# Two one-row transfers in place of one two-row transfer for the softmax maxima of a fused attention kernel

## The chip, the cores and the metric

One core of a Trainium2 chip runs the kernel. The metric is the device time of the kernel in microseconds (us), median of several runs. Data in the arrays is float32 except where a mask or a bias part is bfloat16.

## The reference

16 sequences of 128 tokens by 128 features go through three attention layers with 16 heads of 8 features each:

```python
x = L0(x, ctx)      # two attentions and a feed-forward
#   z  = mha(x, x, causal, masked);   x1 = layernorm(x + z)
#   z  = mha(x1, context, masked);    x2 = layernorm(x1 + z)
#   z  = relu(x2 @ fc1.T + b) @ fc2.T + b;  x3 = layernorm(x2 + z)
x = L1(x, ctx)      # attention of x3 on ctx with biases, output projection
#   out = layernorm(attend(x3, ctx) @ Wo.T + bo + x3)
```

In the masked layers, keys past a length that is counted from the first row of scores get minus infinity; the softmax is over the keys, scaled by 1/sqrt(8).

## The kernel before, in words

**Units.** One unit is one layer of one sequence: 3 layers (SELF, CROSS, OUTER) by 16 sequences are 48 units, in the hand-written order `ORDER` (line 47 on; 0 to 10 mostly SELF and CROSS, then nine rounds SELF, CROSS, OUTER, then four CROSS and one OUTER mixed, then five OUTER). Every engine has its own instruction stream in which it runs `step(u)` for u from -3 to 48; a step works on several units at once: the attention of u, the scores of u+1, the front (transposes and projections) of u+2 and u+3, and the tail of u-1 and u-2. All engines work in order; semaphores tie them together.

**Two products of the same scores.** `packed[:, slot]` holds Q (index 0) and K (index 1) of a unit with four heads (one per block of 32 partitions) in each of four quads; `spread[:, slot]` holds the same data laid out block-diagonally, so that one 128x128 by 128x512 matmul gives the scores of four heads. `score` (L406) gives them with the query on the partitions, for the row maxima. `attend` (L431) gives them transposed, for the exponentials. Extra rows of the operands add terms: row 24 and 25 of `spread[..., 0, ...]` (`NEGMAX_ROW`) carry the negated maxima as a high and a low part, row `SLEN_ROW` of `spread[..., 1, ...]` and row `TLEN_ROW` on of `packed[..., 1, ...]` carry the length mask. There are three slots, `slot_of(u)` is u modulo 3.

**The path of the maxima.** VectorE reduces each of the four score banks (`maxima`, L681), splits the result into two parts (L691, L694: `negmax_parts`), TensorE transposes them (`transpose_negmax`, L419), ScalarE copies the transposed 32x128 tile to `negmax_T` (L567), and SyncE issues the transfer to `spread` (`put_negmax`, L1030): rows 0 to 15 of `negmax_T` (128 values each, one head each) become row 24, rows 16 to 31 become row 25. It counts on `negmax_done[slot]`. `attend(u, 0)` waits for that count.

**SyncE's queue.** All transfers are issued by SyncE in program order. Its step is:

```python
            def step(u):
                put_spread(plus(u, AHEAD - 1))
                put_negmax(plus(u, 1))
                put_length(plus(u, AHEAD - 1), 0)
                put_length(plus(u, AHEAD - 1), 1)
                store(plus(u, -2))
```

`put_spread` waits for the packed Q and K of u+2 and issues four transfers (L1044). `put_length` (L1058) issues, behind the maxima of unit u+1, the length rows of u+2: for a SELF or CROSS unit two transfers, `spread` row from `len_mask` (16 rows of 128 values to one row of 2048) and `packed` rows (16 rows to 4 partitions of 4 by 128); for an OUTER unit only the first, from a tile of zeros `no_mask`. They count on `len_done[slot]`. `store` (L1065) writes a finished sequence.

**TensorE's order.** Its step begins with

```python
                attend(u, 0)
                score(ahead, 0)
                take_high_q(last_front)
                attend(u, 1)
                score(ahead, 1)
```

where `ahead` is u+1. `attend(u, 0)` waits for `negmax_done` of u; `score(ahead, 0)` (L398 to 401) waits for `spread_done` and `len_done` of u+1; `take_high_q` (L372) waits for ScalarE's `high_q` (L583). Behind them come the other quads, then the transposes, the products of the probabilities with V (L449), `transpose_negmax(u+1)`, and the projections of the fronts (L361). ScalarE's stream begins with `exponentials(u, 0)` and `pack_q` (L595, which reads what `take_high_q` left), VectorE's with `maxima(u+1, 0)`, behind the last step's layernorm pieces and `split_k` (L707, L709).

Of the kernel before, what the change touches and what calls it, by code (L numbers as in the profile page):

```python
# [1 line left out]

# [3 lines left out]
F32 = mybir.dt.float32  # L35
# [6 lines left out]
B, S, D, H = 16, 128, 128, 16  # L42
# [8 lines left out]
NEGMAX_ROW, SLEN_ROW, TLEN_ROW = DATA, DATA + 2, DATA + 3  # L51
# [34 lines left out]
def layer_of(unit):  # L86
    return ORDER[unit][0]


def sequence_of(unit):  # L90
    return ORDER[unit][1]


def slot_of(unit):
    return unit % SLOTS
# [12 lines left out]
def plus(unit, n):  # L108
    return unit + n


def exists(unit):
    return 0 <= unit < UNITS
# [18 lines left out]
def xattn_kernel(nc, x, ctx_in, weights, rows, qk_bias, fc1_bias, out):  # L132
    with ExitStack() as stack:
        def sb(name, shape, dt=F32):
            return stack.enter_context(nc.sbuf_tensor(name, shape, dt))
# [7 lines left out]
        def event(name, per, step=1, slot=None):  # L143
            if isinstance(per, int):
                per = {l: per for l in range(LAYERS)}
            return Event(sem(name), per, step, slot)

        def slot_events(name, per):
            return [event(f"{name}{i}", per, 16, i) for i in range(SLOTS)]
# [40 lines left out]
        spread = sb("spread", [128, SLOTS, 2, BLOCKS, QUADS, S], F32R)  # L190
# [10 lines left out]
        negmax_T = sb("negmax_T", [2 * H, S], F32R)  # L201
# [53 lines left out]
        ctx_loaded = [sem(f"ctx_loaded{g}") for g in range(len(LOADS) - 1)]  # L255
        out_stored = sem("out_stored")
        spread_done = slot_events("spread_done", BLOCKS)
        negmax_done = slot_events("negmax_done", 1)
        len_done = slot_events("len_done", {SELF: 2, CROSS: 2, OUTER: 1})

        x_T_done = event("x_T_done", 1)
# [761 lines left out]
        @block.sync  # L1023
        def _(sp):
            def put_negmax(u):
                if not exists(u):
                    return
                i = slot_of(u)
                sp.wait_ge(negmax_T_ready.sem, negmax_T_ready(u))
                sp.dma_start(spread[NEGMAX_ROW:NEGMAX_ROW + 2, i, 0, :, :, :].rearrange("p j q s -> p (j q) s").bitcast(F32),  # L1030
                             negmax_T[:, :].bitcast(F32)).then_inc(negmax_done[i].sem, 16)

            def put_spread(f):

                if not exists(f):
                    return
                i = slot_of(f)
                sp.wait_ge(packed_q.sem, packed_q(f))
                sp.wait_ge(packed_k.sem, packed_k(f))
                if f < SLOTS:  # L1040
                    sp.wait_ge(zeroed[i], 2)
                for j in range(BLOCKS):
                    at = slice(ROWS * j, ROWS * j + DATA)
                    sp.dma_start(spread[at, i, :, j, :, :].bitcast(F32),  # L1044
                                 packed[at, i, :, :, :].bitcast(F32)).then_inc(spread_done[i].sem, 16)

            def put_length(f, part):
                if not exists(f) or (layer_of(f) == OUTER and part == 1):
                    return
                i = slot_of(f)  # L1050
                src = no_mask[:, :] if layer_of(f) == OUTER else len_mask[:, i, :]
                if layer_of(f) != OUTER:
                    sp.wait_ge(len_chain.sem, len_chain(f))
                if part == 0:
                    dst = spread[SLEN_ROW:SLEN_ROW + 1, i, 1, :, :, :].rearrange("p j q s -> p (j q) s")
                else:
                    dst = packed[TLEN_ROW:TLEN_ROW + BLOCKS, i, 1, :, :]
                sp.dma_start(dst.bitcast(F32), src.bitcast(F32)).then_inc(len_done[i].sem, 16)  # L1058

            def store(w):  # L1060
                if not exists(w) or layer_of(w) != OUTER:
                    return
                m = sequence_of(w)
                sp.wait_ge(y_ready.sem, y_ready(w))
                sp.dma_start(out[m, :, :], y_out[:, m, :]).then_inc(out_stored, 16)  # L1065

            def load(dst, src, loaded, g):
                at = slice(LOADS[g], LOADS[g + 1])
                sp.dma_start(dst[:, at, :], src[at, :, :].rearrange("m s d -> s m d")).then_inc(loaded[g], 16)
# [8 lines that stand above are left out]
            sp.dma_start(w_sb[:, 0:LAYERS, :], weights[:, 0:LAYERS, :]).then_inc(weights_in, 16)  # L1078
            load(x_in, x, x_loaded, 0)
            load(x_in, x, x_loaded, 1)  # L1080
            sp.dma_start(qk_bias_sb[:, :, :, :], qk_bias).then_inc(rows_in, 16)
            sp.dma_start(fc1_bias_sb[:, :], fc1_bias).then_inc(rows_in, 16)
            sp.dma_start(w_sb[:, LAYERS:N_WEIGHTS, :], weights[:, LAYERS:N_WEIGHTS, :]).then_inc(weights_in_2, 16)
            sp.dma_start(rows_sb[:, :, :], rows.unsqueeze(0).broadcast_to([128, N_ROWS, D])).then_inc(rows_in, 16)
            load(x_in, x, x_loaded, 2)
            load(ctx, ctx_in, ctx_loaded, 0)
            load(ctx, ctx_in, ctx_loaded, 1)
            load(x_in, x, x_loaded, 3)
            step(1 - AHEAD)
            load(ctx, ctx_in, ctx_loaded, 2)  # L1090
            load(x_in, x, x_loaded, 4)
            step(2 - AHEAD)
            load(ctx, ctx_in, ctx_loaded, 3)
            load(ctx, ctx_in, ctx_loaded, 4)
            step(3 - AHEAD)
            sp.wait_ge(bias_chain, 2 * BIAS_PARTS)
            sp.wait_ge(pool_zeros, 10)
            for part in range(BIAS_PARTS):
                sp.dma_start(bias_parts[QUADS * part:QUADS * part + QUADS, :, :],
                             bias_split[:, part, :, :]).then_inc(bias_in, 16)  # L1100
            for n in range(4 - AHEAD, UNITS + 2):
                step(n)
            sp.wait_ge(out_stored, 16 * B)
# [34 lines left out]
```

## Time and profile before

| | us |
|---|---|
| median of 3 runs | 446.06 (442.49 to 446.37) |
| profiled execution, first to last instruction | 449.3 |
| TensorE busy | 385.4 |
| VectorE busy | 339.0 |
| ScalarE busy | 264.1 |
| GpSimd busy | 75.6 |

The page gives no total for the profiled execution besides its span of 449.3; the span is 0.7% above the median of the runs (the first and last instruction of a run lie inside its time, so what lies around the span is small against the scatter between executions). The granted clock of TensorE was at its upper level for nearly the whole span (mean 0.976). Times of the timeline are counted from the span's start.

### The profile page before, as it was taken

What the parts mean: (1) busy time and instruction counts of PE and PEld (TensorE: products, weight loads), DVE (VectorE), ACT (ScalarE), POOL (GpSimd) and SP (SyncE); (2) the same over time, 40 slices, a digit from 0 to 9 for tenths busy, and PEclk for the clock granted to TensorE, in tenths of its full rate; (3) what the DMA queues carried; (4) which work ended last, traced back from release to release, by engine and by line L of the source; (5) the groups of instructions that cost most, each with busy time, mean ns of one, the idle gap of its engine ahead of it and who ended that gap; (6) DMA issues with size and microseconds to landing.
All of it is one profiled execution on the core that took longest, in us unless ns stands there. A gap on an engine that the chain in (4) does not pass through costs nothing.

```text
span 449.3 us, 10752 instructions
## 1 busy us (share of the span) xinstructions
PE 385.4 (86%) x3464; PEld 282.7 (63%) x3480; DVE 339.0 (75%) x1196; ACT 264.1 (59%) x602; POOL 75.6 (17%) x167
## 2 busy tenths in 40 slices
PE   4368989989898998989989898989999898998864
PEld 3244756766676666766767576666667676776642
DVE  7863778878878877786957878777878878777643
ACT  1235556566567666666656656756757666657532
POOL 8710010011112011111101111111202112111121
PEclk9998999999999999999989999999999999999966
DMA  6125211322311322321321232232231222221300
GB/s 193 35 67 134 46 40 42 65 50 43 71 43 39 72 50 45 65 58 40 67 52 42 50 67 50 46 63 53 47 72 42 60 63 46 57 64 40 65 24 18
DMA packets 22550, 25.66 MB, mean 57 GB/s; under 512 B 3924, under 2 KB 13024, under 8 KB 22496
## 3 DMA queue, kind: packets, MB, share of 16 engines
q1 hardware_dynamic: 22496, 24.99, 25.0%
q8 instruction: 28, 0.46, 0.4%
q14 instruction: 26, 0.21, 0.2%
HBM read 3.61 MB, written 1.05 MB: 10 GB/s over the span
## 4 chain that ended last, share of the span: by engine, by line
PE 44%; DMA 14%; DVE 14%; issue 13%; SPq 9%; ACT 5%; POOL 0%; POOLq 0%; DVEq 0%; ACTq 0%
DMA spread<-negmax_T 13%; SPq L1044 9%; PE attend L431 8%; PE score L406 7%; PE o_bank L449 6%; PE k_bank L361 5%; PE q_bank L361 3%; DVE negmax L681 3%; PE score L409 3%; PE q_bank L372 3%; PE attend L434 2%; PE attend L419 2%; ACT high_q L583 1%; DVE x L757 1%; DVE scaled L752 1%
## 5 line engine op out<-in xcount | busy, mean ns | idle before, releaser
L681 DVE TENSOR_REDUCE negmax<-score 128x4 f32<-128x512 f32 x192 | 129.5, 689 | 42.6 <-PE score L409 23.2
L540 ACT ACTIVATE probs<-attend 128x512 f32<-128x512 f32 x192 | 110.9, 596 | 24.0 <-PE attend L431 12.0
L431 PE MATMUL attend<-spread,packed 128*128 128x512 f32 x192 | 90.6, 474 | 19.0 <-DMA spread<-negmax_T 15.8
L406 PE MATMUL score<-spread,packed 128*128 128x512 f32 x192 | 92.9, 484 | 13.8 <-issue 11.7
L361 PE MATMUL k_bank<-xc_T,w_packed 128*128 128x128 f32 x384 | 53.9, 285 | 9.7 <-DVE junk L720 8.3
L431 PEld LDWEIGHTS attend<-spread,packed 128*128 128x128 f32 x192 | 37.5, 196 | 38.2 <-DMA spread<-negmax_T 21.8
L406 PEld LDWEIGHTS score<-spread,packed 128*128 128x128 f32 x192 | 37.6, 196 | 32.4 <-issue 18.3
L575 ACT ACTIVATE high_k<-k_bank,flags 128x512 fp32r<-128x512 f32 x48 | 33.0, 688 | 40.7 <-PE k_bank L361 40.7
L361 PEld LDWEIGHTS k_bank<-xc_T,w_packed 128*128 128x128 f32 x384 | 49.5, 197 | 9.8 <-issue 8.5
L449 PE MATMUL o_bank<-probs,v_aug 128*32 128x128 f32 x1536 | 53.3, 281 | 0.0
L361 PE MATMUL q_bank<-xc_T,w_packed 128*128 128x128 f32 x384 | 52.2, 280 | 0.3
L583 ACT ACTIVATE high_q<-q_bank,flags 128x512 fp32r<-128x512 f32 x48 | 33.0, 687 | 32.6 <-PE q_bank L361 32.6
L361 PEld LDWEIGHTS q_bank<-xc_T,w_packed 128*128 128x128 f32 x384 | 49.3, 197 | 1.2 <-issue 0.8
L449 PEld LDWEIGHTS o_bank<-probs,v_aug 128*32 128x32 f32 x1536 | 40.1, 112 | 7.4 <-issue 3.9
L567 ACT CAST negmax_T<-attend 32x128 fp32r<-32x128 f32 x48 | 12.2, 254 | 49.2 <-PE attend L419 49.2
L919 POOL TENSOR_TENSOR rstd<-var_eps,minus_half 128x1 f32<-128x1 f32 x32 | 17.5, 548 | 126.8 <-DVE var_eps L748 126.8
L926 POOL TENSOR_TENSOR rstd<-var_eps,minus_half 128x1 f32<-128x1 f32 x32 | 17.6, 549 | 92.1 <-DVE var_eps L748 92.1
L595 ACT ACTIVATE packed<-q_bank,flags 128x512 fp32r<-128x512 f32 x32 | 22.0, 689 | 18.4 <-PE q_bank L372 18.2
L372 PE MATMUL q_bank<-high_q,minus_ident 128*128 128x512 f32 x48 | 24.5, 510 | 2.7 <-ACT high_q L583 2.0
L709 DVE SCALAR_TENSOR_TENSOR packed<-k_bank,flags,high_k 128x512 fp32r<-128x512 f32 x32 | 23.5, 736 | 3.6 <-ACT high_k L575 3.6
L409 PE MATMUL score<-future_s,ident_b 128*128 128x512 bf16 x64 | 26.2, 410 | 0.0
L434 PE MATMUL attend<-future_t,ident_b 128*128 128x512 bf16 x64 | 25.2, 394 | 0.0
(121 smaller groups left out, 580.1 us busy)
## 6 DMA issues: line engine op xcount, KB each, us to landing
spread<-packed SPq DMA_DIRECT2D x192, 96.0 KB
out_dram<-y_out SPq DMA_DIRECT2D x16, 64.0 KB, 1.6
spread<-negmax_T SPq DMA_DIRECT2D x48, 16.0 KB
rows_sb<-rows_dram SPq DMA_DIRECT2D x1, 704.0 KB
w_sb<-weights_dram SPq DMA_DIRECT2D x1, 576.0 KB, 4.4
spread<-len_mask SPq DMA_DIRECT2D x32, 8.0 KB
packed<-len_mask SPq DMA_DIRECT2D x32, 8.0 KB
x_in<-x_dram SPq DMA_DIRECT2D x1, 512.0 KB, 3.8
```

What stands on the lines that cost most here:

```text
L361: last = nc.tensor.matmul(dst[:, q * S:(q + 1) * S], w_packed[:, 2 * l + kind, q, :, :], src, start=l != OUTER and q == 0, stop=q == QUADS ...
L372: nc.tensor.matmul(q_bank[:, :], minus_ident[:, :], high_q[:, :, :], start=False, stop=True, skip_group_check=True).then_inc(q_split_done. ...
L406: last = nc.tensor.matmul(dst[:, :], packed[:, i, 0, q, :], spread[:, i, 1, :, q, :], start=True, stop=l != SELF)
L409: last = nc.tensor.matmul(dst[:, :], ident_b[:, :], future_s[:, :].unsqueeze(1).broadcast_to([128, BLOCKS, S]), start=False, stop=True)
L431: last = nc.tensor.matmul(dst[:, :], packed[:, i, 1, q, :], spread[:, i, 0, :, q, :], start=True, stop=l != SELF)
L434: last = nc.tensor.matmul(dst[:, :], ident_b[:, :], future_t[:, :].unsqueeze(1).broadcast_to([128, BLOCKS, S]), start=False, stop=True)
L449: last = nc.tensor.matmul(o_bank[ROWS * j:ROWS * j + ROWS, a * S:(a + 1) * S], v_aug[:, slot_of(u), BLOCKS * a + j, ROWS * b:ROWS * b + ROWS],
L540: nc.scalar.activation(probs[:, q, :], attend_bank[q % 2][:, :], ACT.Exp, scale=float(DK) ** -0.5).then_inc(exp_done.sem, 1)
L575: nc.scalar.activation(high_k[:, :, :].rearrange("p q s -> p (q s)"), k_bank[:, :], ACT.Copy, scale=flags[:, 1:2]).then_inc(high_k_ready.s ...
L583: nc.scalar.activation(high_q[:, :, :].rearrange("p q s -> p (q s)"), q_bank[:, :], ACT.Copy, scale=flags[:, 0:1]).then_inc(high_q_ready.s ...
L681: nc.vector.tensor_reduce(negmax[:, :].rearrange("p (j q) -> p j q", q=QUADS)[:, :, q], score_bank[q % 2][:, :].rearrange("p (j t) -> p j ...
L1044: sp.dma_start(spread[at, i, :, j, :, :].bitcast(F32), packed[at, i, :, :, :].bitcast(F32)).then_inc(spread_done[i].sem, 16)
```

## The change

`put_negmax` issues two transfers, one for each part: rows 0 to 15 of `negmax_T` to row 24, rows 16 to 31 to row 25. Both count on the same semaphore, which is therefore expected to reach twice the former count for each unit (2 x 16 in place of 16). Nothing else differs.

```diff
-        negmax_done = slot_events("negmax_done", 1)
+        negmax_done = slot_events("negmax_done", 2)
...
                 sp.wait_ge(negmax_T_ready.sem, negmax_T_ready(u))
-                sp.dma_start(spread[NEGMAX_ROW:NEGMAX_ROW + 2, i, 0, :, :, :].rearrange("p j q s -> p (j q) s").bitcast(F32),
-                             negmax_T[:, :].bitcast(F32)).then_inc(negmax_done[i].sem, 16)
+                for part in range(2):
+                    row = NEGMAX_ROW + part
+                    sp.dma_start(spread[row:row + 1, i, 0, :, :, :].rearrange("p j q s -> p (j q) s").bitcast(F32),
+                                 negmax_T[H * part:H * part + H, :].bitcast(F32)).then_inc(negmax_done[i].sem, 16)
```

## Rows read from the trace of the kernel before

**Rows 1.** The page's first line: span of the profiled execution

```profile
span 449.3 us, 10752 instructions
```

**Rows 2.** The page's chain of work that ended last: shares by engine

```profile
PE 44%; DMA 14%; DVE 14%; issue 13%; SPq 9%; ACT 5%; POOL 0%; POOLq 0%; DVEq 0%; ACTq 0%
```

**Rows 3.** The view of waits, whole span: who waited, total us, times, longest

```profile
PEld attend L431 <- DMA spread<-negmax_T: 21.8, 30, 2.9
...
PE score L406 <- issue: 11.7, 22, 1.3
```

**Rows 4.** View by tile (spread, len_mask), SyncE's issues: ns min/median/max, first and last start

```profile
L1030 SPq DMA_DIRECT2D spread<-negmax_T x48: 647/662/668, 35.1 to 434.9; - x48
L1058 SPq DMA_DIRECT2D spread<-len_mask x32: 573/574/613, 25.5 to 385.8; - x32
...
L1058 SPq DMA_DIRECT2D packed<-len_mask x32: 669/677/702, 26.2 to 386.4; - x32
```

**Rows 5.** Timeline, SELF before SELF: start us, us, engine, line, what [idle before <-releaser]

```profile
45.53 0.66 SPq L1030 DMA_DIRECT2D spread<-negmax_T  x1
...
46.23 0.57 SPq L1058 DMA_DIRECT2D spread<-len_mask  x1
...
46.85 0.68 SPq L1058 DMA_DIRECT2D packed<-len_mask  x1
...
47.90 0.51 PE L431 MATMUL attend<-spread,packed 128*128 128x512 f32 x1 [0.38 <-DMA spread<-negmax_T]
...
48.83 0.47 PE L406 MATMUL score<-spread,packed 128*128 128x512 f32 x1 [0.19 <-issue]
```

**Rows 6.** Windows of that stretch: busy by engine, clock, DMA share, GB/s

```profile
46.85:47.30 0.45, 0.45 (x7) 0.45 (x5) 0.41 (x2) 0.28 (x2) 0.00 (x0) 1.00 0.12 34
47.44:47.64 0.20, 0.09 (x1) 0.00 (x0) 0.19 (x1) 0.08 (x1) 0.00 (x0) 1.00 0.18 41
...
48.34:48.80 0.46, 0.30 (x2) 0.01 (x1) 0.32 (x4) 0.12 (x1) 0.03 (x1) 1.00 0.00 0
```

**Rows 7.** Timeline, last step in which two length transfers decide

```profile
385.10 0.66 SPq L1030 DMA_DIRECT2D spread<-negmax_T  x1
...
388.41 0.47 PE L406 MATMUL score<-spread,packed 128*128 128x512 f32 x1
```

**Rows 8.** Timeline, CROSS before OUTER (one length transfer)

```profile
243.33 0.66 SPq L1030 DMA_DIRECT2D spread<-negmax_T  x1
...
244.04 0.57 SPq L1058 DMA_DIRECT2D spread<-no_mask  x1
...
245.64 0.49 PE L431 MATMUL attend<-spread,packed 128*128 128x512 f32 x1 [0.17 <-DMA spread<-negmax_T]
...
246.00 0.47 PE L406 MATMUL score<-spread,packed 128*128 128x512 f32 x1
...
246.31 0.43 PE L372 MATMUL q_bank<-high_q,minus_ident 128*128 128x512 f32 x1
...
246.82 0.69 DVE L681 TENSOR_REDUCE negmax<-score 128x4 f32<-128x512 f32 x1
```

**Rows 9.** Timeline, SELF before CROSS in a round of three

```profile
185.38 0.69 ACT L583 ACTIVATE high_q<-q_bank,flags 128x512 fp32r<-128x512 f32 x1 [1.10 <-PE q_bank L361]
...
185.54 0.50 PE L406 MATMUL score<-spread,packed 128*128 128x512 f32 x1
...
186.08 0.69 DVE L681 TENSOR_REDUCE negmax<-score 128x4 f32<-128x512 f32 x1 [0.46 <-PE score L406]
...
186.12 0.50 PE L372 MATMUL q_bank<-high_q,minus_ident 128*128 128x512 f32 x1
```

**Rows 10.** The page's DMA queues: packets, MB, share of 16 engines' span

```profile
q8 instruction: 28, 0.46, 0.4%
```

**Rows 11.** Timeline, another step of CROSS before OUTER

```profile
293.48 0.66 SPq L1030 DMA_DIRECT2D spread<-negmax_T  x1
...
297.57 0.47 PE L406 MATMUL score<-spread,packed 128*128 128x512 f32 x1 [1.29 <-issue]
```

## The prediction, made before the change was timed

> **What bounds the kernel now.** I read the page first: one execution of 449.3 us [rows 1], against a median of 446.06 of the timed runs. The chain of work that ended last is TensorE's for 44%; 14% is DMA, and another 13% is "issue", time for which the page names no releaser [rows 2]. So the loop runs through TensorE but leaves it standing at certain points. The view of waits says where: attend (L431) stands for the maxima's transfer 30 times, and score (L406) 22 times for something unnamed, 11.7 us in all [rows 3]. Both sit at the head of TensorE's step, where attend(u, 0) is followed by score(u+1, 0) and everything else is queued behind.
>
> The unnamed wait decides this case, so I followed it in the timeline. Call T the start of the issue of the maxima. In a step whose next unit is SELF, SyncE issues the maxima at T, the first length row at T+0.70, the second length transfer at T+1.32; attend starts at T+2.37 and score at T+3.30, after 0.19 us idle [rows 5]. The DMA windows fit: the maxima's data moves until T+1.77 at a share of 0.12, about 2 of 16 engines; the first length row is a short burst that ends at T+2.11; from T+2.81 on nothing moves, and score starts 0.5 us after that silence begins [rows 6]. The gap from the end of the maxima's data to attend is 0.6 us too, so 0.5 to 0.6 us is what lies between last data and released waiter, and score is released by the second length transfer. The test of this is a step whose next unit is OUTER, with only one length transfer: there score starts at T+2.67 [rows 8], 0.63 earlier, which is the 0.62 us between the starts of the two length issues [rows 5]. Going through all 47 steps that have a following score, the pair T, score keeps these two distances almost everywhere; the last step of the first kind has 3.31 [rows 7]. So what ends last at the head of the step is not the maxima but the length transfer issued behind them.
>
> **The change, part by part.**
>
> *Issues.* One issue of 0.66 us goes, two come [rows 4]. The trace has no one-row transfer of maxima, but it has one of exactly that form: 16 rows of 128 values into one row of 2048, the first length transfer, 0.574 us [rows 4], 0.62 from start to start [rows 5]. I take that for each. The lengths are then issued 2 x 0.62 - 0.70 = 0.54 us later after T. From below the price of one is half of the two-row issue plus the gap, 0.33 + 0.05 = 0.38, which makes the shift 0.06; from above it is that of the second length transfer, 0.68 + 0.05 = 0.73 [rows 4], which makes it 0.76.
>
> *The maxima themselves.* The second row leaves at T+0.62. A transfer of that form is usable by a waiter at most 2.67 - 0.71 = 1.96 after the start of its issue [rows 8], so attend can start at T+2.5 to T+2.6 in place of T+2.30 to T+2.37. I take 0.2 later. This is no term of the sum, since score starts later still: it would be at T+3.84, or at T+3.21 before an OUTER unit, and attend needs only 0.36 ahead of it [rows 8].
>
> *What is queued behind.* On SyncE: the lengths (counted above), the store, and the next put_spread. That one waits for the packed Q of a unit whose take_high_q comes after the score; SyncE has ended its issues by T+2.00 in rows 5 while score starts at T+3.30, so 0.54 more does not reach it. On TensorE the whole step is behind score. ScalarE's wait before it overwrites negmax_T, for the transfer of the unit before, has long been met. The added count costs nothing.
>
> *How much of 0.54 stays.* Score starts the four maxima on VectorE, these the split, the transpose, the copy and the next T; that chain is closed, so a later score is a later next T, unless something else was last behind the score. I sorted the 47 steps:
> - 28 steps (22 before a SELF or CROSS unit, 6 before an OUTER) show TensorE and VectorE waiting behind score, as in rows 5. Full price: 28 x 0.54 = 15.1 us.
> - 9 steps of SELF before CROSS in the rounds of three: take_high_q starts 0.58 after score because ScalarE's high_q ends only at 186.07 [rows 9]; in rows 8, without that wait, it follows after 0.31. 0.27 us is absorbed, 0.27 stays: 2.4 us.
> - 6 steps of CROSS before OUTER: the first maximum starts 0.82 after score [rows 8], since VectorE was still busy, against 0.54 where it waited for score [rows 9]. 0.28 to 0.3 is absorbed, 0.24 stays: 1.4 us.
> - 4 steps near the ends, where score was held by other work: 0.3 us together.
>
> Sum 19.2 us. The profiled execution would take 449.3 + 19.2 = 468.5, and the median 446.06 + 19.2 = 465.3; I state 465.0.
>
> *Bounds.* With the shift at 0.06 only the 28 steps pay, 1.7 us: 448. With 0.76: 28 x 0.76 + 9 x 0.49 + 6 x 0.46 + 0.9 = 29.3: 475. The value taken is that of the row with the same shape, not the middle.
>
> *A cost I cannot place.* In five steps score is later than its pattern. In the one shown it starts at T+4.09 in place of T+2.67 [rows 11]. The page counts 28 instruction loads that took 0.4% of 16 engines' span [rows 10], 0.4% x 16 x 449.3 / 28 = 1.0 us each: a one-row transfer that runs in a burst over many engines waits for the one that is busy with such a load. The five steps lose 4.1 us together (1.4, 0.9, 0.8, 0.55, 0.5). The change moves the lengths in time and turns the maxima into transfers of the same many-engine kind; this loss can vanish or double: -4 to +4 us, centre kept.
>
> *A rule.* The windows show the two-row transfer at 0.12 of the engines for 0.45 us and the one-row one as a burst inside 0.2 us [rows 6]. The Trainium skill ("DMA: Bandwidth & Descriptors", section "Why a DMA increments its semaphore by 16 and not by 1") says that a transfer uses the largest number of engines up to 16 that divides the slowest dimension of both sides, which gives 2 before and 16 after, so by that rule alone the maxima's data phase would shrink by some 0.3 us and the change be a gain; that is part of rival 2. The same page's "Rules for kernel authors" speaks against it: two transfers to separate halves run on the same engines and one transfer is better.
>
> **The rivals.**
>
> *Rival 1: the lengths do not gate score.* Then the unnamed wait is TensorE's own, and only attend's landing counts: 0.2 to 0.26 later in the 30 waits of rows 3, 6 to 8 us, 453. For it: the view names no releaser. Against: the 0.63 between rows 5 and rows 8.
>
> *Rival 2: not slower.* The cost of an issue goes by the rows it writes, 0.33 each, or SyncE overlaps the two. Mechanism: SyncE has the second length transfer out as early as before, and the maxima, over many engines, land no later. It decides from a start-to-start distance of 0.35 us per one-row issue (2 x 0.35 = 0.70). The time is then 446, and 442 if the five late scores also go. For it: the shorter data phase. Against: all 48 first length rows cost about 0.57 although they write one row (32 of them in rows 4), only 0.09 less than two rows.
>
> *Rival 3: the forecast with the absorbed part larger*, the stream behind score being caught by VectorE or ScalarE in the 28 steps too, some 0.3 each as in rows 8: 28 x 0.24 + 4 = 10.7, 457. Against: VectorE stood idle ahead of the first maximum in those steps.
>
> **How the numbers follow.** Forecast 0.72, rival 3 0.10, rival 1 0.11, rival 2 0.07. The likeliest gives 465. Its own range is 461 to 471 (the instruction loads). Rival 2 and a part of rival 1 may stay outside; from above the costlier issue with more late scores gives 472. Range 453 to 472. About 1% is what a measurement of this kernel can tell from no change: slower by more takes the forecast, rival 3 and most of rival 1, 0.89; within 1% the rest of rival 1 and most of rival 2, 0.08; faster 0.03.
>
> **What would show it.** In the profile after: 96 issues at L1030 of 0.57 us; the first length issue at T+1.24 and the second at T+1.86; attend at about T+2.5; score at T+3.84 in steps like rows 5 and near T+3.2 in steps like rows 8; the "issue" wait ahead of L406 several times its 11.7 us. Wrong would be: lengths issued at T+0.7 (rival 2), score's distance from T grown by 0.2 only (rival 1), or grown by 0.54 with the distance from score to the next T shrunk in the 28 steps (rival 3).

## The result, and the profile after

The changed kernel takes 473.64 us (472.73 to 473.94, 4 runs) against 446.22 for the kernel before, a ratio of 1.064 (1.059 to 1.069): 27.4 us slower. The forecast was 465 with a range up to 472. The direction and the main mechanism held; the size was short by 8.6 us. In the traces a little over half of what is missing is a cost for which the sum had no term, TensorE's clock. Ratios are of fast executions: one that is over 1.5% above the fastest of its kernel counts as slow, and two of the six of experiment 9 and the profiled one of experiment 5 do.

The page after, its first line and the chain by engine (shares of the span):

```profile
span 471.1 us, 10816 instructions
...
PE 41%; SPq 20%; DMA 14%; issue 12%; DVE 7%; ACT 5%; POOL 0%; POOLq 0%; ACTq 0%; DVEq 0%
```

SyncE's queue went from 9% of the chain [rows 2] to 20%, VectorE from 14% to 7%. The view of waits and SyncE's issues from the view by tile answer to rows 3 and rows 4 (lines are 27 or 29 lower in this kernel: attend is L402, score L377, the maxima L1003, the lengths L1031):

```profile
PEld attend L402 <- DMA spread<-negmax_T: 34.1, 34, 2.9
...
PE score L377 <- issue: 23.0, 41, 1.6
```

```profile
L1003 SPq DMA_DIRECT2D spread<-negmax_T x96: 503/582/840, 34.5 to 456.4; - x96
L1031 SPq DMA_DIRECT2D spread<-len_mask x32: 582/582/1517, 24.6 to 404.5; - x32
```

The unnamed wait ahead of score rose from 11.7 us in 22 steps to 23.0 in 41, and a one-row issue costs 0.58 us, as the length row of the same form did. The timeline of the step that rows 5 show:

```profile
45.50 1.21 SPq L1003 DMA_DIRECT2D spread<-negmax_T  x2
...
46.76 0.58 SPq L1031 DMA_DIRECT2D spread<-len_mask  x1
...
47.38 0.70 SPq L1031 DMA_DIRECT2D packed<-len_mask  x1
...
48.03 0.50 PE L402 MATMUL attend<-spread,packed 128*128 128x512 f32 x1 [0.54 <-DMA spread<-negmax_T]
...
49.37 0.47 PE L377 MATMUL score<-spread,packed 128*128 128x512 f32 x1 [0.61 <-issue]
```

From T = 45.50 the lengths leave at T+1.26 and T+1.88 (before T+0.70 and T+1.32), attend starts at T+2.53 (2.37), score at T+3.87 (3.30). The shift of score is the shift of the lengths, not that of the maxima. Before an OUTER unit, the step of rows 8:

```profile
255.91 1.21 SPq L1003 DMA_DIRECT2D spread<-negmax_T  x2
...
257.15 0.58 SPq L1031 DMA_DIRECT2D spread<-no_mask  x1
...
258.44 0.50 PE L402 MATMUL attend<-spread,packed 128*128 128x512 f32 x1 [0.44 <-DMA spread<-negmax_T]
...
259.10 0.47 PE L377 MATMUL score<-spread,packed 128*128 128x512 f32 x1 [0.16 <-issue]
```

Score is at T+3.19 in place of T+2.67. The windows of the two rows' data in the first of these steps (columns as in rows 6):

```profile
46.74:46.94 0.20, 0.20 (x4) 0.20 (x4) 0.20 (x1) 0.20 (x2) 0.00 (x0) 1.00 0.16 36
47.36:47.56 0.20, 0.14 (x2) 0.00 (x0) 0.17 (x2) 0.02 (x1) 0.00 (x0) 1.00 0.18 41
```

Each row is now a burst inside 0.2 us, where the two-row transfer moved for 0.45 us at 0.12 [rows 6]. By the rule on the number of engines (the Trainium skill, "DMA: Bandwidth & Descriptors", section "Why a DMA increments its semaphore by 16 and not by 1") the two-row transfer uses 2 engines and a one-row transfer 16, and each engine's last descriptor adds 1 to the semaphore. The traces agree: beside its packets of 512 bytes the two-row transfer has 2 packets of 4 bytes, each one-row transfer 16. But the shorter data phase was no gain, since the second row starts 0.62 us later.

### The profile page after: what moved, and what is told of

The parts are those of the page before. It is cut to its first block, busy times and chain, and to the rows that moved or that the text cites. A ratio compares the mean times of both kernels' runs of the same rounds, so it can differ in the third digit from the quotient of the medians.

```text
span 471.1 us, 10816 instructions
## 1 busy us (share of the span) xinstructions
PE 387.8 (82%) x3480; PEld 284.0 (60%) x3480; DVE 338.8 (72%) x1196; ACT 264.1 (56%) x602; POOL 75.6 (16%) x167
## 4 chain that ended last, share of the span: by engine, by line
PE 41%; SPq 20%; DMA 14%; issue 12%; DVE 7%; ACT 5%; POOL 0%; POOLq 0%; ACTq 0%; DVEq 0%
SPq L1017 16%; DMA spread<-negmax_T 14%; PE attend L402 8%; PE score L377 7%; PE o_bank L420 5%; SPq L1003 4%; PE k_bank L332 4%; PE q_bank L332 3%; PE score L380 3%; PE q_bank L343 2%; PE attend L405 2%; ACT packed L564 2%; DVE negmax L652 1%; ACT packed L566 1%; PE attend L390 1%
## 5 line engine op out<-in xcount | busy, mean ns | idle before, releaser
L402 PE MATMUL attend<-spread,packed 128*128 128x512 f32 x192 | 91.6, 479 | 31.3 <-DMA spread<-negmax_T 26.5
L377 PE MATMUL score<-spread,packed 128*128 128x512 f32 x192 | 93.7, 488 | 24.0 <-issue 23.0
L402 PEld LDWEIGHTS attend<-spread,packed 128*128 128x128 f32 x192 | 37.9, 198 | 51.9 <-DMA spread<-negmax_T 34.1
L377 PEld LDWEIGHTS score<-spread,packed 128*128 128x128 f32 x192 | 38.3, 199 | 45.7 <-issue 35.4
L343 PE MATMUL q_bank<-high_q,minus_ident 128*128 128x512 f32 x48 | 22.8, 476 | 0.9 <-ACT high_q L554 0.8
```

What stands on the lines that cost most here:

```text
L343: nc.tensor.matmul(q_bank[:, :], minus_ident[:, :], high_q[:, :, :], start=False, stop=True, skip_group_check=True).then_inc(q_split_done. ...
L377: last = nc.tensor.matmul(dst[:, :], packed[:, i, 0, q, :], spread[:, i, 1, :, q, :], start=True, stop=l != SELF)
L402: last = nc.tensor.matmul(dst[:, :], packed[:, i, 1, q, :], spread[:, i, 0, :, q, :], start=True, stop=l != SELF)
```

## The experiments

In all of them T is the start of the issue of the maxima. Each is compared with runs of the kernel before on the same chip (medians 445.3 to 446.5).

**1. The kernel before, once more.** No edit.

> The kernel before, once more, to see how far one profiled execution lies from the median. If the profiled execution of before (span 449.3) was a slow one, this span is near 443 to 445 with fewer late scores, and the change cost the profile 27 us as it cost the median; if the profile is typical and only the time outside the span differs, the span is again 449 and the total about 452. Time 446 by both.

Measured 444.57 (ratio 0.998, 0.996 to 1.001); its profiled execution has a span of 442.6, with 444.4 for the whole. The trace on which the prediction rested, with 449.3, was therefore an execution some 6 us longer than usual. Adding the timeline up over the 47 steps shows where: T to score 151.2 us there and 149.1 here, score to the end of the next copy of negmax_T 241.5 there and 235.6 here. Of the second difference, 4.5 us lie in three steps that had TensorE's clock at its lower level for part of the stretch (the first, the 23rd and the last: 7.12, 6.65 and 5.72 us there, 5.52, 5.19 and 4.26 here).

**2. Only the delay of the lengths.** Two-row transfer kept, one issue of one-row form put behind it, into a spare tile with a semaphore of its own.

```diff
...
                              negmax_T[:, :].bitcast(F32)).then_inc(negmax_done[i].sem, 16)
+                if u > 0:
+                    sp.wait_ge(spare_done, 16 * u)
+                sp.dma_start(spare[:, :, :], no_mask[:, :].bitcast(F32)).then_inc(spare_done, 16)
...
```

> The two-row transfer stays; behind it SyncE issues one transfer of one-row form (zeros into a spare tile), so the length transfers leave 0.62 us later and nothing else changes. Theory (score is gated by the length transfers): attend stays at T+2.3, score goes to T+3.92 before SELF and CROSS units and T+3.28 before OUTER units, time 470 to 477, as with the change or a little more. Rival (the maxima land later or in a worse way): 446 to 449.

Measured 476.53 (ratio 1.068, 1.063 to 1.073). The timeline of a SELF step:

```profile
348.46 0.66 SPq L1032 DMA_DIRECT2D spread<-negmax_T  x1
...
349.17 0.58 SPq L1036 DMA_DIRECT2D spare<-no_mask  x1
...
349.80 0.58 SPq L1063 DMA_DIRECT2D spread<-len_mask  x1
...
350.42 0.71 SPq L1063 DMA_DIRECT2D packed<-len_mask  x1
...
350.82 0.50 PE L433 MATMUL attend<-spread,packed 128*128 128x512 f32 x1 [0.73 <-DMA spread<-negmax_T]
...
352.43 0.47 PE L408 MATMUL score<-spread,packed 128*128 128x512 f32 x1 [1.11 <-issue]
```

Attend is where it was (T+2.36), score at T+3.97. The maxima are not touched, and the time is that of the change and a little more. That the maxima's own landing makes the cost is out: it is the delay of what is issued behind them.

**3 and 4. Without the length transfers**, in the kernel before and in the changed one. Both leave out the length mask in both products.

```diff
-                    pe.wait_ge(len_done[i].sem, len_done[i](u))
...
-                    dve.wait_ge(len_done[i].sem, len_done[i](before))
...
-                put_length(plus(u, AHEAD - 1), 0)
-                put_length(plus(u, AHEAD - 1), 1)
```

> The kernel before without both length transfers and without the waits on them (the length mask is left out of both products). Theory: score is freed, it starts 0.36 after attend in every step, at T+2.66, so 22 steps gain 0.63: 430 to 435. Rival (score's unnamed wait is TensorE's own): 444 to 447.

> The changed kernel with the same left out. Theory: now only the landing of the second row counts, attend at T+2.53 in place of T+2.30 where it waits: 5 to 9 us over the same kernel with the two-row transfer, 437 to 442. Rival (the one-row form itself is what costs): the full 27 us over it.

Measured 431.15 (ratio 0.969, 0.964 to 0.973) and 440.63 (0.990, 0.987 to 0.993). So the lengths held up score in the kernel before already, for 14 us, and the change by itself, with no lengths behind it in the queue, costs 9.5 us. That is about what attend's later start gives (the medians are T+2.54 and T+2.36, and 47 x 0.18 = 8.5), so it is the later landing of the second row. A third of the 27 us would be there without the lengths; with them this part is hidden, since score is later still.

**5. Four half rows.** A doubled price; the semaphore then counts four transfers.

```diff
...
-                for part in range(2):
-                    row = NEGMAX_ROW + part
-                    sp.dma_start(spread[row:row + 1, i, 0, :, :, :].rearrange("p j q s -> p (j q) s").bitcast(F32),
-                                 negmax_T[H * part:H * part + H, :].bitcast(F32)).then_inc(negmax_done[i].sem, 16)
+                for part in range(4):
+                    row, half = NEGMAX_ROW + part // 2, part % 2
+                    sp.dma_start(spread[row:row + 1, i, 0, 2 * half:2 * half + 2, :, :].rearrange("p j q s -> p (j q) s").bitcast(F32),
+                                 negmax_T[8 * part:8 * part + 8, :].bitcast(F32)).then_inc(negmax_done[i].sem, 16)
```

> The maxima go out in four transfers of half a row (8 rows of 128 values to 1024 of a row). Theory: each further issue costs 0.62 us of SyncE ahead of the lengths; score goes from T+3.86 to T+5.1 and from T+3.20 to T+4.44, nothing is left to absorb it: 47 x 1.24 = 58 us over the changed kernel, 527 to 537. If an issue of half the data costs half: 29 us, 500 to 505.

Measured 569.89 (ratio 1.274, 1.266 to 1.281), dearer than either expectation. The view by tile and a step of the timeline:

```profile
L1003 SPq DMA_DIRECT2D spread<-negmax_T x192: 620/638/1497, 34.5 to 557.9; - x192
```

```profile
420.57 2.73 SPq L1003 DMA_DIRECT2D spread<-negmax_T  x4
...
423.34 0.54 SPq L1031 DMA_DIRECT2D spread<-len_mask  x1
...
423.92 0.68 SPq L1031 DMA_DIRECT2D packed<-len_mask  x1
...
424.48 0.54 PE L402 MATMUL attend<-spread,packed 128*128 128x512 f32 x1 [1.89 <-DMA spread<-negmax_T]
...
425.89 0.77 PE L377 MATMUL score<-spread,packed 128*128 128x512 f32 x1 [0.87 <-issue]
```

An issue does not get cheaper with the data: a half row costs 0.64, a row 0.58. Score is at T+5.32, 1.46 later than with the change, 47 x 1.46 = 69 us; 96 were measured over the changed kernel. The other 27 us lie behind score: in the traces score to the end of the next copy took 271.4 us over the 47 steps, against 236.1 with the change. TensorE's clock goes with it: 26 of the 47 steps had the lower level in that stretch, against 4 with the change. It is also seen in one window of the middle of each trace (the seventh figure is the granted clock), first the kernel before of experiment 1, then the changed kernel, then this one:

```profile
50.00:420.00 370.00, 339.21 (x3198) 251.88 (x3212) 292.82 (x1077) 238.07 (x531) 50.41 (x113) 1.00 0.26 54
```

```profile
50.00:440.00 390.00, 340.26 (x3179) 251.93 (x3178) 291.74 (x1073) 236.08 (x526) 48.94 (x112) 0.99 0.24 51
```

```profile
50.00:540.00 490.00, 385.11 (x3188) 278.27 (x3186) 296.28 (x1080) 242.84 (x529) 50.60 (x115) 0.89 0.19 41
```

**6. The second row issued by ScalarE**, behind its copy of negmax_T; SyncE issues the first row alone.

```diff
                 nc.scalar.copy(negmax_T[:, :], nm_T_ps).then_inc(negmax_T_ready.sem, 1)
+                act.wait_ge(negmax_T_ready.sem, negmax_T_ready(u))
+                i, row = slot_of(u), NEGMAX_ROW + 1
+                nc.scalar.dma_start(spread[row:row + 1, i, 0, :, :, :].rearrange("p j q s -> p (j q) s").bitcast(F32),
+                                    negmax_T[H:2 * H, :].bitcast(F32)).then_inc(negmax_done[i].sem, 16)
...
```

> The changed kernel with the second row issued by ScalarE behind its copy of negmax_T; SyncE issues the first row and then the lengths. Theory: the lengths leave 0.62 after T in place of 0.70, so score is where it was before the change or 0.08 earlier, and the 27 us go, less what 0.6 us of issue costs ScalarE in each step: 442 to 452. Rival (two transfers in themselves cost, by many engines and instruction loads): 460 or more.

Measured 457.7 (ratio 1.025, 1.021 to 1.030): 16 of the 27 us come back, less than I expected, and 458 lies between the two expectations. The timeline and the view of waits tell why:

```profile
332.76 0.57 SPq L1005 DMA_DIRECT2D spread<-negmax_T  x1
332.76 0.52 ACTq L541 DMA_DIRECT2D spread<-negmax_T  x1
...
333.38 0.83 SPq L1033 DMA_DIRECT2D spread<-len_mask  x1
333.38 0.37 ACT L519 COPY o_sb<-o_bank 128x256 f32<-128x256 f32 x1 [0.65 <-ACT negmax_T L538]
...
334.25 0.69 SPq L1033 DMA_DIRECT2D packed<-len_mask  x1
...
336.24 0.47 PE L377 MATMUL score<-spread,packed 128*128 128x512 f32 x1 [0.64 <-issue]
```

```profile
ACT o_sb L519 <- ACT negmax_T L538: 20.3, 31, 0.9
...
PEld o_bank L430 <- ACT o_sb L519: 16.0, 30, 1.3
```

ScalarE's own issue of 0.52 us stands ahead of its evacuation of o_bank, for which TensorE now waits 16.0 us in all, against 1.0 in the changed kernel; and SyncE's first length issue took 0.83 here in place of 0.57 (median of the 32: 0.82), so the second left at T+1.49 and score started at T+3.48, not T+3.22. Against experiment 1, T to score is 7.3 us longer over the 47 steps and score to the next copy 6.1. That two issuers slow each other is what these lines suggest; it was not tried by itself.

**7 and 8. Score waits for what it reads.** Score reads the spread row (first length transfer), attend of the next step the packed rows (second). Both counted on one semaphore and score waited for both. Split, with all work kept:

```diff
-        len_done = slot_events("len_done", {SELF: 2, CROSS: 2, OUTER: 1})
+        len_done = slot_events("len_done", 1)
+        len2_done = slot_events("len2_done", {SELF: 1, CROSS: 1})
...
                     pe.wait_ge(negmax_done[i].sem, negmax_done[i](u))
+                    pe.wait_ge(len2_done[i].sem, len2_done[i](u))
...
-                sp.dma_start(dst.bitcast(F32), src.bitcast(F32)).then_inc(len_done[i].sem, 16)
+                sp.dma_start(dst.bitcast(F32), src.bitcast(F32)).then_inc((len2_done if part else len_done)[i].sem, 16)
```

> The kernel before, with a semaphore of its own for the second length transfer; score waits for the first only (it reads the spread row), attend of the next step for the second (it reads the packed rows). No work is left out. Theory: before SELF and CROSS units score goes from T+3.30 to T+2.66, 22 steps gain 0.63: 430 to 435, as without the lengths. Rival (the wait on the packed rows is not what holds score): 444 to 447.

> The changed kernel with the same. Theory: score is at T+3.20 in every step, gated by the first length transfer behind two issues: 31 steps gain 0.66 against the changed kernel, 453 to 459, which stays 20 us or more over the same edit on the kernel before.

Measured 435.58 (ratio 0.976, 0.973 to 0.979), 0.6 over the expected range, and 454.52 (1.016, 1.010 to 1.022). In the first, score no longer stands after attend:

```profile
314.94 0.67 SPq L1033 DMA_DIRECT2D spread<-negmax_T  x1
...
315.64 0.57 SPq L1061 DMA_DIRECT2D spread<-len_mask  x1
...
316.26 0.68 SPq L1061 DMA_DIRECT2D packed<-len_mask  x1
...
317.30 0.50 PE L433 MATMUL attend<-spread,packed 128*128 128x512 f32 x1 [0.35 <-DMA spread<-negmax_T]
...
317.63 0.46 PE L407 MATMUL score<-spread,packed 128*128 128x512 f32 x1
```

This version beats both kernels, by 11 and 38 us. With it, the two one-row transfers still cost 18 to 19 us (454.5 against 435.6), as the lengths still leave 0.54 later and the first of them is needed.

**9 and 10. The clock.** The changed kernel again, and the changed kernel with products that fill TensorE's wait ahead of score. They write a part of the score bank that score then overwrites.

```diff
...
                 l, i = layer_of(u), slot_of(u)
+                if q == 0 and u > 0 and l != OUTER:
+                    pe.wait_ge(max_done.sem, max_done(*quad_before(u, q, 2)))
+                    for _ in range(2 if l == CROSS else 5):
+                        nc.tensor.matmul(score_bank[0][:, 0:128], ident[:, :], ident[:, :], start=True, stop=True)
```

> The changed kernel once more, for the scatter of its granted clock and of the late scores over many executions. Theory (the longer idle time at the head of a step costs clock as well): 472 to 476, mean granted clock about 0.965 against 0.975 for the kernel before, a dip to the lower level in the middle of the span in most executions. If the clock plays no part, both have the same mean clock.

> The changed kernel with 5 (SELF) or 2 (CROSS) extra 128x128 products of the identity ahead of score, in the time that TensorE stands there; they write a part of the score bank that score overwrites, so the result is the same. Theory: score stays at T+3.86, the clock keeps its upper level in the middle of the span (0.98), and 2 to 5 us come back: 468 to 472. If the clock plays no part: 473 to 476.

Measured 473.76 (ratio 1.058, 1.052 to 1.063; six executions of 469.1 to 480.8, granted clock 0.941 to 0.967, mean 0.956) and 476.4 (ratio 1.070, 1.065 to 1.074; clock 0.962 to 0.979, mean 0.971), which is above both expectations. The kernel before had a mean of 0.975 over eleven executions beside them. The clock part of the theory held, the time did not come back: between T and score, steps before SELF and CROSS units now show a median of 4.13 us in place of 3.86, so the fillers lie partly in the way. From score to the next copy the 47 steps took 231.1 us, against 236.1 in the trace of the changed kernel and 239.6 in that of experiment 9. The 5.0 us between the first two lie in the four steps in which the changed kernel's clock was low behind score (the first, the 20th, the 23rd and the last); all but one of the others agree to 0.1 us. With the fillers only the last step has such a stretch, a shorter one. What it looks like, in the changed kernel (windows before, in and behind it):

```profile
205.00:213.00 8.00, 5.79 (x65) 4.66 (x65) 5.45 (x23) 4.03 (x10) 0.55 (x1) 1.00 0.30 67
213.10:216.50 3.40, 3.40 (x10) 1.95 (x8) 2.14 (x5) 1.77 (x3) 0.22 (x1) 0.50 0.14 28
216.50:222.00 5.50, 5.41 (x69) 4.58 (x68) 3.89 (x18) 2.89 (x8) 0.45 (x1) 1.00 0.28 59
```

For 3.4 us the clock was 1.2 GHz (0.50) in place of 2.4, behind 8 us in which TensorE had been busy for 5.8; in the chain the 128x512 products take 0.43 us there in place of 0.23, and the step needed 6.64 us from score to the next copy where its kind takes 5.19.

## Why the prediction was right, and where it was wrong

Against the usual execution of the kernel before (experiment 1, span 442.6) the changed one is 28.5 us longer in the trace. Adding up the timelines over the 47 steps gives this account:

| piece | before (exp. 1) | changed | forecast |
|---|---|---|---|
| T to score | 149.1 | 176.8: +25.7 by the pattern, +2.0 by steps later than it | +25.4; the late steps at 0 (-4 to +4) |
| score to next copy: absorbed | 235.6 | -4.5 (experiment 10, 231.1) | -6.2 |
| score to next copy: clock | | +5.0 (236.1 - 231.1) | no term |
| copy to next T | 8.4 | 8.4 | 0 |
| sum | | +28.2 | +19.2 |

- *The unnamed wait is the second length transfer*: right. Experiments 2, 3 and 7 each show it, and the 0.62 between rows 5 and rows 8 was enough to find it.
- *The price of an issue, shift 0.54*: right; 0.56 before SELF and CROSS units, 0.52 before OUTER ones. The row of the same form gave it to 0.01 us.
- *The maxima 0.2 later, no term of the sum*: right, 0.16 to 0.23, hidden behind score. Experiment 4 gives what it would cost unhidden, 9.5 us.
- *What is absorbed*: the places were right. In a SELF step before CROSS take_high_q now follows score after 0.31 [rows 9 had 0.58], and in a CROSS step before OUTER the first maximum starts 0.51 after score [rows 8 had 0.82]:

```profile
195.19 0.47 PE L377 MATMUL score<-spread,packed 128*128 128x512 f32 x1 [0.29 <-issue]
...
195.50 0.40 PE L343 MATMUL q_bank<-high_q,minus_ident 128*128 128x512 f32 x1
...
259.61 0.69 DVE L652 TENSOR_REDUCE negmax<-score 128x4 f32<-128x512 f32 x1 [0.18 <-PE score L377]
```

  The total was 1.7 us less than forecast.
- *The step that failed* is the sum's assumption that a step behind score takes its time whatever the wait ahead of it. It does not: TensorE stands longer at the head of each step and its clock falls to the lower level more often; with the wait filled (experiment 10) it did not fall in the middle of the span, and with a longer one (experiment 5) it fell in 26 steps. The sum had no term for it, and in the table this is 5.0 of the 9.0 us missing; the late steps, held at 0 and measured at +2.0, the absorption, 4.5 for 6.2, and 0.3 of the pattern are the rest.
- *How firm the 5.0 is.* It compares single traces. The kernel before had no such stretch in the steps of experiment 1, but in the trace of the prediction it had three (4.5 us); the changed kernel had four in its trace and six in that of experiment 9 (5.0 and 8.5 us over experiment 10). Nor does an execution's mean clock give its time: the changed kernel's four took 471.1, 471.6, 471.2 and 470.9 us at 0.954, 0.975, 0.955 and 0.973. So the clock's direction is shown, but its share of the 27.4 us between the medians is known only roughly.
- *The base.* I scaled nothing and added the 19.2 to the median, which was sound, but I took the profiled execution for a usual one. It already held the three stretches at the lower clock and 4.6 us of late scores (six steps; the prediction counted five and 4.1 us). The difference between the two profiles, 449.3 to 471.1, is 21.8 and looks like the forecast; the medians moved by 27.4.
- *Late scores*, which the prediction puts down to instruction loads: they came in both kernels, 8 steps and 5.2 us in the changed one against 4 steps and 2.8 in experiment 1. The new form is that a maxima transfer can be caught too, and then attend itself is late:

```profile
281.65 1.21 SPq L1003 DMA_DIRECT2D spread<-negmax_T  x2
...
285.53 0.50 PE L402 MATMUL attend<-spread,packed 128*128 128x512 f32 x1 [1.78 <-DMA spread<-negmax_T]
```

```profile
283.60:283.80 0.20, 0.14 (x2) 0.00 (x0) 0.20 (x3) 0.02 (x1) 0.01 (x1) 1.00 0.06 13
283.80:284.80 1.00, 0.00 (x0) 0.00 (x0) 1.00 (x3) 0.67 (x1) 0.54 (x1) 1.00 0.05 9
```

  Attend starts at T+3.88 in place of 2.53. The records of the single packets narrow it: 15 of the second row's 16 packets of 512 bytes start by 283.68, the last at 284.09, and a packet of an instruction load (16 KB, queue q8) lasts from 283.22 to 284.10. The row is thus complete 0.47 us later than in the step from T = 45.50; the other 0.9 of the 1.35 us stays open. In the traces of the two kernels (before, experiment 1, changed, experiment 9), 25 of the 28 late scores (by over 0.2 us, in the first 43 steps) have a load of one of the two instruction queues, q8 or q14, where the transfers move, against 26 of the 144 others. So the loads are a likely cause, and those of q14, which the prediction left out, belong to them; but no experiment took the loads away.
- *Rivals*: that the lengths do not gate score, and that an issue costs by its rows, are out by experiments 2 and 5. Of rival 3, more absorption, nothing was seen.

## What to carry to other kernels

A transfer that is split costs its extra issue to everything that the same engine issues behind it; so look for who waits on the next transfers in the queue, not only on the one that is split. A wait that a view leaves unnamed can be identified by comparing two kinds of steps that differ by one instruction in the queue. Where a semaphore counts two transfers and the reader needs only the first, a second semaphore lets the reader go earlier, here worth 11 us. And a wait ahead of TensorE's work can cost more than its own length, since the work behind it may run at the lower clock.

## What the runs showed of the hardware

- The price of an issue on SyncE hardly depends on the data: two rows 0.66, one row 0.58, half a row 0.64 us. The Trainium skill ("DMA: Bandwidth & Descriptors", section "Issuing engines are not separate DMA queues") calls the time to initiate a DMA usually small relative to the DMA itself; for these transfers it is not, 0.58 us of issue against a burst of 0.2 us of data and 1.9 us in all from issue to landing.
- TensorE's clock is part of the price of waiting: in the middle of the span the granted share was 1.00 before, 0.99 with the change and 0.89 with four issues, where 27 of the 96 us came on top of the later scores. A stretch of 3.4 us at 1.2 GHz cost a step 1.45 us.
- One profiled execution was 6 us off the usual one in a kernel whose runs agree within about 1%.
